# Two transformer layers with experts: W1 copied ahead of the remainder, the second pair's sums among the attention additions, the last queries and keys in another bank

**Profiler page.** The page is one execution under the profiler, slowest core; times in us unless marked ns, Lnnn a source line. Parts: engine busy times, 40 slices in busy tenths (PEclk is TensorE's granted clock), DMA queues, the critical chain, the costliest instruction groups (busy, mean ns, idle before and its releaser), DMA issues.

```text
span 779.3 us, 19644 instructions
## 1 busy us (share of the span) xinstructions
PE 734.8 (94%) x6336; PEld 653.9 (84%) x6336; DVE 567.9 (73%) x1265; ACT 397.4 (51%) x873; POOL 453.8 (58%) x577
## 2 busy tenths in 40 slices
PE   6999999999999999999996999899989889999994
PEld 4888854989999999999986999777778678888983
DVE  5878863887787776777748778389899766677642
ACT  5445444444544444544533888546668564544411
POOL 3777767998867776985422223023367635666363
PEclk9999999999999999999998999989999999999998
DMA  9799653344444434433149886235447765666342
GB/s 252 218 267 276 195 131 95 89 137 128 114 118 121 122 103 128 132 112 96 62 138 277 266 278 218 58 69 115 107 98 177 214 229 132 146 145 148 58 52 30
DMA packets 151106, 113.99 MB, mean 146 GB/s; under 512 B 59360, under 2 KB 141283, under 8 KB 151013
## 3 DMA queue, kind: packets, MB, share of 16 engines
q1 hardware_dynamic: 137812, 86.94, 40.4%
q0 software_dynamic: 12624, 25.35, 13.1%
q10 hardware_dynamic: 576, 0.53, 0.4%
HBM read 68.68 MB, written 40.80 MB: 140 GB/s over the span
## 4 chain that ended last, share of the span: by engine, by line
PE 78%; DVE 12%; issue 4%; ACT 3%; POOL 1%; DVEq 1%; DMA 0%; POOLq 0%; ACTq 0%
PE bank L864 13%; PE bank L1134 11%; PE banks L882 10%; PE bank L935 6%; PE banks L1145 5%; PE banks L738 4%; PE banks L803 3%; PE bank L745 3%; PE banks L952 3%; PE banks L792 3%; DVE rw L1687 2%; PE bank L1041 2%; PE bank L1024 2%; PE bank L851 1%; DVE rt L1679 1%
## 5 line engine op out<-in xcount | busy, mean ns | idle before, releaser
L864 PE MATMUL bank<-rw,rt 128*128 128x128 f32 x1136 | 139.8, 276 | 4.9 <-DVE rt L1679 4.0
L864 PEld LDWEIGHTS bank<-rw,rt 128*128 128x128 f32 x1136 | 132.5, 192 | 8.1 <-DVE rt L1679 6.6
L882 PE MATMUL banks<-r_split,rt_split 128*128 x852 | 118.8, 289 | 0.1
L2131 POOL DMA_INDIRECT ults_by_choice_and_token<-rw,y_id x71 | 79.6, 1121 | 61.2 <-ACT rw L1297 54.3
L882 PEld LDWEIGHTS banks<-r_split,rt_split 128*128 128x128 f32 x852 | 106.1, 191 | 0.3 <-issue 0.3
L1290 ACT ACTIVATE rt_split<-rw 128x512 fp32r<-128x512 f32 x71 | 44.7, 630 | 102.3 <-DVE rw L1687 100.7
L1693 DVE TENSOR_TENSOR rt_split<-rw,rt_split 128x512 fp32r<-128x512 f32 x71 | 60.3, 849 | 48.7 <-ACT rt_split L1290 48.7
L1134 PE MATMUL bank<-r_split 128*128 128x512 f32 x384 | 89.6, 391 | 1.3 <-issue 1.1
L1687 DVE TENSOR_TENSOR rw<-rw 128x512 f32<-128x512 f32 x71 | 76.8, 1082 | 18.8 <-ACT rw L1284 18.3
L1134 PEld LDWEIGHTS bank<-r_split 128*128 128x128 f32 x384 | 71.5, 188 | 16.3 <-issue 1.9
L2230 POOL DMA_INDIRECT out_x<-r,idx x32 | 50.2, 1568 | 53.1 <-DVE r L1989 45.3
(11 more groups left out here) (253 smaller groups left out, 1569.7 us busy)
## 6 DMA issues: line engine op xcount, KB each, us to landing
rt<-in_w SPq DMA_DIRECT2D x24, 512.0 KB, 4.8
rw<-rows_by_expert SPq DMA_DIRECT2D x71, 128.0 KB
r<-in_w SPq DMA_DIRECT2D x16, 512.0 KB, 7.2
rt<-ults_by_choice_and_token SPq DMA_DIRECT2D x32, 256.0 KB, 3.6
rw<-in_x SPq DMA_DIRECT2D x16, 256.0 KB, 5.2
rw<-in_sin_q SPq DMA_DIRECT2D x32, 128.0 KB
rw<-x_layer SPq DMA_DIRECT2D x16, 256.0 KB
x_plus_bias<-rw SPq DMA_DIRECT2D x16, 256.0 KB, 2.9
```

What stands on the lines that cost most here:

```text
L864: last = pe.matmul(bank[1 + t % 2][:, k * P:(k + 1) * P], c_w1[:, t % 2, c, k * P:(k + 1) * P], c_xT[:, t % 2, c, :], start=c == 0, stop=c ...
L882: last = pe.matmul(bank[6 + t % 2][:, 0:D], h[:, t % XB, c, :], w[:, ds(e2, 1), o + c * D:o + (c + 1) * D], start=n == 0, stop=n == 3 * HC ...
L2131: pool.indirect_dma_start(y0_d[:, :], bass.IndirectOffsetOnAxis(y_id[:, t:t + 1].bitcast(I32), 0), c_y[:, t % XB, :], None, bounds_check=l ...
```

**Old kernel.**

| what | value |
|---|---|
| time, three runs | 781.14 us median (780.14 to 783.71) |
| profiled execution | 781.04 us; its span 779.3 us |
| busy, TensorE matmul / VectorE / ScalarE / GpSimd | 734.8 (94%) / 567.9 (73%) / 397.4 (51%) / 453.8 us (58%) |
| chain that ended last | PE 78%, DVE 12%, issue 4%, ACT 3% |
| PE busy, 250 to 300 us | 50.00 of 50 us, granted clock 1.00 |
| PE busy, 400 to 430 us | 23.87 of 30 us, granted clock 0.89 |
| PE busy, 500 to 510 us | 6.74 of 10 us, granted clock 0.68 |

**Computes.**

```python
x = L0_attn_x                                   # 2 x 2048 tokens, 256 wide
xn = _layernorm(x)
x = x + linear_attention(xn) + experts0(xn)     # experts0: 8 experts, the best 2 of each token
xn = _layernorm(x)
x = x + block_attention(xn) + experts1(xn)      # blocks of 64 tokens; each expert takes its best 512 tokens
# experts0, per expert e:   h = square(relu(xf @ w1[e]));  y = h @ w2[e]
#                           out = top_w[:, 0] * y_first + top_w[:, 1] * y_second
# block_attention:          q, k, v = src @ Wq + bq, ...;  softmax(q @ k.T) @ v @ Wo + bo
# experts1, routing:        scores = (x_flat @ Wg.T).T;  top_vals, token_idx = top_k(scores, 512)
```

**Change tried.** It does three things. On VectorE, `copy_w1(t)` comes ahead of `low0(t - 2)` in each step. The two `combine` of pair 1, its moments and its scale, which stood behind the last attention addition, stand among the additions of tiles 27 to 31; the transpose of pair 0 on TensorE moves from behind the last `attend` to behind that of tile 29 (`NT - 3`). The last pair's second half of queries and keys is formed in bank 1, not bank 3, and TensorE waits for 4 copies fewer before the first count.

```diff
-            def queries_keys(v, halves=range(2)):
+            def queries_keys(v, halves=range(2), banks=(2, 3)):
...
-                                last = pe.matmul(bank[2 + b][:, j % 2 * D:(j % 2 + 1) * D], w[:, c, j * P:(j + 1) * P],
+                                last = pe.matmul(bank[banks[b]][:, j % 2 * D:(j % 2 + 1) * D], w[:, c, j * P:(j + 1) * P],
...
                 attend(i)
                 if i == NE:
                     bias_of_values()
-            transpose_unit(Unit(0, 0, 2))
+                elif i == NT - 3:
+                    transpose_unit(Unit(0, 0, 2))
...
             scores(Step(0, 0))
-            queries_keys(last_u, [1])
+            queries_keys(last_u, [1], (2, 1))
             arrive(pe)
-            pe.wait_ge(qk1_sb, 4 * NU)
+            pe.wait_ge(qk1_sb, 4 * NU - 4)
...
-            def keep_queries_keys(v):
+            def keep_queries_keys(v, banks=(2, 3)):
                 for j in range(2 * DC):
                     act.wait_ge(qk1_ps, 2 * v.u + j // 2 + 1)
-                    act.activation(qk_all[:, j, ds(2 * P * v.u, 2 * P)], bank[2 + j // 2][:, j % 2 * D:(j % 2 + 1) * D],
+                    act.activation(qk_all[:, j, ds(2 * P * v.u, 2 * P)], bank[banks[j // 2]][:, j % 2 * D:(j % 2 + 1) * D],
...
-            keep_queries_keys(last_u)
+            keep_queries_keys(last_u, (2, 1))
...
             for t in range(2, ST0 + 2):
-                low0(t - 2)
                 if t < ST0:
                     copy_w1(t)
+                low0(t - 2)
...
                 elif i in (NE + 8, NE + 9):
                     combine(0, i - NE - 8)
-                elif i == NE + 10:
-                    moments_unit(0)
-                elif i == NE + 11:
-                    scale_unit(0)
+                elif i in (NE + 10, NE + 13):
+                    moments_unit((i - NE) // 13)
+                elif i in (NE + 11, NE + 14):
+                    scale_unit((i - NE) // 14)
+                if i in (NE + 11, NE + 12):
+                    combine(1, i - NE - 11)
             for u in range(NU + 1):
-                if 1 <= u < NU:
+                if 2 <= u < NU:
                     combine(u, 0)
```

**Predicted.** In each of three places something other than VectorE's saved work sets the end: TensorE's waits for the W1 copy, the second pair's sums, ScalarE's key copies. 3.7 + 3.3 + 0.6 = 7.6 us off 781.1 gives 773.5, between 770.0 and 777.5.

**After the run.** The edit saved 1.2% of the run time.

| | before | after |
|---|---|---|
| time, four runs each, one chip | 781.52 us median (780.14 to 783.71) | 771.05 us median (769.38 to 774.95) |
| profiled execution; its span | 781.04; 779.3 us | 769.38; 767.6 us |
| VectorE busy | 567.9 us | 573.7 us |

The ratio is 0.9882 (95% interval 0.9861 to 0.9903): 9.2 us less (7.6 to 10.9); the two medians lie 10.5 us apart. The forecast was 773.5 us.

A forecast was written before the change was run, and what follows sets the result against it.

The forecast's parts named there:

- the three places: Expert stage of layer 0, turn to layer 1, start of the search: the change acts there, 7.6 us in sum.
- the expert stage: Layer 0, about 143 to 398 us: the earlier W1 copy removes most of TensorE's five longer waits, 3.7 us counted.
- the turn: Turn to layer 1: second pair's sums among the additions let its transpose start near 418.7, not 421.28; 3.3 us counted.
- the row of 4.14 against 2.83 us: Turn: TensorE's 24 products after its idle time take 4.14 us, 2.83 later; upper clock level gives 0 to 2 us.
- The search: Search start: first count, no longer waiting for ScalarE's last key copies, starts 0.9 us earlier; 0.6 us counted.
- The way to a slower time: Pair's loads 4 us late hold up additions; stretched copy delays some 20 remainders until result matmuls wait: 789 us; slower 0.02.

**Why the prediction was right, and where a term was too small.**

The forecast was 773.5 us, from 770.0 to 777.5; the time was 771.05 us, against 781.52 before (ratio 0.9882, 0.9861 to 0.9903). The direction, the three places and the mechanism held. One term, the expert stage's, was about half of what was measured: 3.7 us against 7.2 in the traces, and 8.4 with that part alone. The sum came nearer than this term because another was not reached: the turn was put at 3.3 us and gave 2.0 alone. That the total lies in the range is in part luck.

**The main cause** is that the W1 copy runs while VectorE waited for ScalarE's high part. With that part of the change alone the kernel took 772.37 us, 8.4 us less (7.0 to 9.8). VectorE falls behind where GpSimd rotates queries: a remainder of 0.69 us takes 2.06 beside three of the rotation's products. With the rotation cut to 2 of 128 columns and the copy left in place, 5.2 us went (4.3 to 6.2), and with both changes 6.9 (5.5 to 8.3), so the copy's move added only about 1.6 us where there was little rotation. The move pays because it gives the copy slack that absorbs the delays that GpSimd causes. The forecast had the copy ready about 0.7 us earlier, the length of the wait; but the copy also passes the remainder behind that wait. From the copy's end to the start of its hidden products lay 0.79 us before and 2.57 us after (medians of steps 4 to 70), and after the change never less than 0.51 us. VectorE's operations are still stretched then (six copies take over 1.5 us, up to 2.46), but no step is late for it.

**The step that failed: 3.7 us for the expert stage.** The forecast capped it with the idle time of 4.0 us that the matmul row gives to the W1 copy. The ends of matmuls are modelled in the profile, so part of a wait can hide as busy time in that row. The kernel before, in the windows view (length, then busy us of PE, PEld, DVE, ACT and POOL, with instructions), in the three stretches with late steps:

```profile
150.00:175.00 25.00, 23.59 (x196) 22.81 (x196) 20.56 (x22) 10.26 (x25) 23.07 (x29) 1.00 0.47 129
307.00:330.00 23.00, 22.71 (x196) 22.24 (x195) 17.99 (x20) 11.22 (x27) 21.22 (x25) 1.00 0.43 123
344.00:366.00 22.00, 21.23 (x182) 20.66 (x181) 17.92 (x18) 9.79 (x25) 15.90 (x18) 1.00 0.34 96
```

By matmuls, TensorE lacks 1.41 + 0.29 + 0.77 = 2.5 us of being full, by weight loads 2.19 + 0.76 + 1.34 = 4.3 us. The starts of the steps in these stretches are late by about 4.3 us in all, against 3.43 or 4.30 us a step (3.43 us without an attention product between, 4.30 with one). Stretches of the same length there after the change, which hold 612 matmuls instead of 574:

```profile
147.00:172.00 25.00, 25.00 (x214) 24.69 (x213) 17.68 (x23) 11.85 (x27) 23.45 (x31) 1.00 0.44 120
304.00:327.00 23.00, 23.00 (x203) 23.00 (x203) 20.75 (x21) 12.16 (x28) 20.61 (x25) 1.00 0.46 125
338.00:360.00 22.00, 22.00 (x195) 22.00 (x194) 20.93 (x21) 11.51 (x27) 19.14 (x22) 1.00 0.38 108
```

Weight loads fill 69.7 of 70 us. One late step, in the timeline of the kernel before (start us, us, engine, line, operation, [idle before, releaser]) and then of the kernel after:

```profile
328.48 1.95 PE L864 MATMUL bank<-rw,rt 128*128 128x128 f32 x16
...
330.56 2.43 DVE L1679 COPY rt<-r 128x1024 f32 x1
...
333.05 1.86 PEld L864 LDWEIGHTS bank<-rw,rt 128*128 128x128 f32 x16 [1.21 <-DVE rt L1679]
333.05 2.05 PE L864 MATMUL bank<-rw,rt 128*128 128x128 f32 x16 [0.97 <-DVE rt L1679]
```

```profile
324.37 1.40 DVE L1680 COPY rt<-r 128x1024 f32 x1
...
324.44 1.95 PE L864 MATMUL bank<-rw,rt 128*128 128x128 f32 x16
...
327.88 1.95 PE L864 MATMUL bank<-rw,rt 128*128 128x128 f32 x16
```

The two groups of hidden products start 4.57 us apart before and 3.44 after: 1.13 us in one step, where the matmul row has 0.97 us of idle time and the weight loads 1.21. Before, the stretched copy of 2.43 us ends 0.06 us ahead of the products that need it; after, the same step's copy, stretched to 1.40 us, ends 2.11 us ahead. Over steps 0 to 70 the starts give 7.2 us, and this repeats: with the full rotation these steps take 258.8 to 259.6 us in all five traces with the copy in its old place, 252.4 in all seven with it moved. What the part gave alone beyond this, 8.4 against 7.2 us, is within its interval. The Trainium skill, Perfetto Trace Analysis, section "Identifying the Most-Contended Engine", says that matmul busy time is not a good measure of how close TensorE is to its roofline, and names the weight loads' busy share, beside the achieved arithmetic, in its place. It says this of the distance from the roofline and not of waits; here the weight loads come nearer for the waits too (4.3 against 2.5 us, with 4.3 late).

**The turn: 3.3 us forecast.** The second pair's sums among the additions, with the transpose moved, gave 2.0 us alone (1.0 to 3.0), and 3.0 us in the trace of the whole change. The 2.6 us by which pair 1's transpose should start earlier were 2.8. The transpose does not carry it: moved alone, it made the kernel 2.3 us slower (1.1 to 3.4); the sums were not moved alone. The clock stayed at its upper level, as hoped (1.00 against 0.89 in the stretch from 400 to 430 us), yet this brought less than the row of 4.14 against 2.83 us promised: pair 2's transpose waited 0.74 us for its normalised rows and pair 3's sums 0.51 us for a load. How much of the turn's gain is the clock's stays open. Ten extra products that kept the clock up in the kernel before brought its pairs 1.7 us forward in one trace, as much as the turn's part alone kept up to the last pair in its trace (1.6 us), but they gave nothing measurable in the time (ratio 0.9999, 0.9984 to 1.0013).

**The search: 0.6 us forecast.** The new bank alone gave 0.8 us, from 2.0 less to 0.5 more, so its time does not show the term. The traces do: the first `judge` starts 10.5 to 10.6 us behind the last pair's transpose in all seven traces with the new bank and 11.2 in all seven without it, 0.6 to 0.7 us earlier. The further 1.2 us in the trace of the whole change come from a shorter stretch at the lower clock (6.83 us, 10.24 before). That is not the bank's doing as far as shown: another execution of the changed kernel had 10.24 us there, and two kernels with the old bank 3.41.

**The way to a slower time did not come.** The forecast named late loads of the second pair that hold up the additions, and remainders late behind a stretched copy. The sums of that pair ran without a wait for a load, and the steps are 3.43 or 4.30 us apart from step 3 to step 69, so no result matmul waited for a remainder.

**What to carry to other kernels.**

Where a pipeline is close to its limit, measure the spacing of the steps by their starts, and take the weight loads' idle time, not the matmuls', for a first estimate of what a wait costs TensorE; here it came to 6.8 of 7.2 us, the matmuls' to 4.3. Work that needs nothing from the wait ahead of it belongs into that wait, and what it passes there counts into its slack as well as the wait itself, above all on an engine whose operations another engine can stretch. Before a transpose or a count is moved alone, ask which engine's work really ends last.

**What the runs showed of the hardware.**

The lower clock level behind the start of the search lasted 10.24 us in one execution of the changed kernel, 6.83 and 3.41 us in two others, so one profile does not price it. Nine small products in TensorE's idle times there kept the clock at 1.00 in three traces and took 2.1 to 2.6 us off the changed kernel (769.07 against 771.67 us side by side). At the turn, the lower level came in all six traces in which TensorE waited for the second pair's sums without extra products, for 3.41 or 6.83 us. And a VectorE operation took three times its 0.69 us beside GpSimd's products of 0.46 us, although the two share no data.
